# An attention and FFN kernel whose chain through two spare PSUM banks is laid over all eight slots of a step

## What was changed

The work on the two spare banks is put in another order: q, then k, of step k+1 in TensorE's slots 0 to 2, x2's transposes and the FFN of step k-2 in slots 2 to 4 (one pair a slot), v of step k+1 in slots 4 and 5, Wo of step k-1 in slots 6 and 7. The waits that hand the banks on are set to match. TensorE does the value products behind the next slot's scores instead of ahead of the shift. ScalarE does the take-out of the values last in a slot and takes q of step k+1 out in slots 0 and 2, k in 2 and 3; it norms x in slot 7 a step earlier than before, and x1 in slots 1 and 2. VectorE does the diagonal copies of v in groups of three and one, both transposes of v in slot 1, and the second residual in slot 0 of the next step. GpSimd's rests of q and k, roots and outputs move in the same way (not shown), as do the loads and spreads in the DMA queue; the semaphore of the stores is split by the step's parity. In the first two steps the order is mostly that of before. Two `outputs` of the last step but two go from GpSimd to VectorE in the ending.

```diff
@@ -678,32 +681,35 @@
 
             def step(at, done2, done, cur, nxt, slots=range(SLOTS)):
                 for s in slots:
-                    if done2 and s == 1:
-                        main_of_x2t(at.shift(-2), 0)
-                        main_of_x2t(at.shift(-2), 1)
-                    if done2 and s in (2, 3):
-                        ffn_out(at.shift(-2), s - 2)
-                    if nxt and s == (0 if done else 2):
+                    if done2 and s in (3, 4):
+                        main_of_x2t(at.shift(-2), s - 3)
+                    if done2 and s in (4, 5):
+                        ffn_out(at.shift(-2), s - 4)
+                    if nxt and not done and s == 2:
                         norm_x(at.shift(1))
-                    if nxt and s in (3, 4):
+                    if nxt and not done and s in (3, 4):
                         q_taken_out(at.shift(1), s - 3)
-                    if nxt and s in (4, 5):
-                        k_taken_out(at.shift(1), s - 4)
+                    if nxt and done and s == 2:
+                        q_taken_out(at.shift(1), 1)
+                    if nxt and s in ((2, 3) if done else (4, 5)):
+                        k_taken_out(at.shift(1), s - (2 if done else 4))
                     if nxt and s in (5, 6):
                         v_half_out(at.shift(1), s - 5)
-                    if cur:
-                        exp_bank(at, s)
+                    exp_bank(at, s)
+                    for st, q in lagged(s, TURN_LAG, cur, done, at):
+                        main_of_probs(st, q)
+                    window_bank(at, s)
                     for st, o in lagged_octet(s, TAKE_LAG, cur, done, at):
                         take_out(st, o)
-                    for st, q in lagged(s, TURN_LAG, cur, done, at):
-                        main_of_probs(st, q)
-                    if cur:
-                        window_bank(at, s)
-                    if done and s == 7:
-                        norm_x1(at.shift(-1), 0)
-                        norm_x1(at.shift(-1), 1)
+                    if nxt and done and s == 0:
+                        q_taken_out(at.shift(1), 0)
+                    if done2 and s in (1, 2):
+                        norm_x1(at.shift(-2), s - 1)
+                    if s == 7 and at.k + 2 < STEPS:
+                        norm_x(at.shift(2))
 
             def ending(last, prev):
+                ffn_out(prev.shift(-1), 1)
                 exp_bank(last, 5)
                 take_out(prev, 3)
                 main_of_probs(last, 1)
@@ -860,7 +866,7 @@
 
                 if not is_last(at):
                     if at.k > 1:
-                        dve.wait_ge(stored[pr], at.shift(-1).before(16))
+                        dve.wait_ge(stored[pr][at.par], 16 * (at.k // 2))
                 dve.scalar_tensor_tensor(x1_of(at, pr), out_bank(at, pr)[:, :], bo_sb[:, 0:1], xr_sb[:, pr, :],
                                          ALU.add, ALU.add).then_inc(x1_ready, 1)
 
@@ -876,7 +882,7 @@
                                   ALU.subtract).then_inc(ft_out, 1)
 
             def outputs(at, pr):
-                if at.k == STEPS - 2 and pr == 0:
+                if at.k == STEPS - 3 and pr == 0:
                     dve.wait_ge(out_ready, at.before(2))
                 dve.wait_ge(ff_out, at.after(2, pr))
                 dve.tensor_tensor(ff_of(at, pr), ff_of(at, pr), bias_sb[:, :], ALU.add).then_inc(ff_biased, 1)
@@ -915,32 +921,30 @@
 
             def step(at, done2, done, cur, nxt, slots=range(SLOTS)):
                 for s in slots:
-                    if cur:
-                        maxima(at, s)
-                    if cur and not done and s in (0, 1, 4):
+                    maxima(at, s)
+                    if not done and s in (0, 1, 4):
                         dequantise((1, 2, None, None, 3)[s])
-                    if done2 and s == 1:
-                        rest_of_x2t(at.shift(-2), 0)
-                        rest_of_x2t(at.shift(-2), 1)
-                    if cur and not done and s == 1:
+                    if done2 and s in (3, 4):
+                        rest_of_x2t(at.shift(-2), s - 3)
+                    if done2 and s == 0:
+                        residual(at.shift(-2), 1)
+                        moments_x1(at.shift(-2), 1)
+                    if not done and s == 1:
                         moments_x(at.shift(1))
-                    if cur and s == (3 if done else 5) and at.k + 2 < STEPS:
+                    if s == (3 if done else 5) and at.k + 2 < STEPS:
                         moments_x(at.shift(2))
-                    if cur and s == 5:
-                        v_diagonals(at, 1, range(0, 2))
+                    if done and s == 1:
+                        turn_v(at, 0)
+                        turn_v(at, 1)
                     if nxt and s in (5, 6):
                         rest_of_v(at.shift(1), s - 5)
-                    if done and s == 0:
-                        v_diagonals(at.shift(-1), 1, range(2, NB))
-                    if done and s == 1:
-                        turn_v(at, 1)
-                    if cur and s in (2, 4):
-                        v_diagonals(at, 0, range(s - 2, s))
-                    if done and s in (6, 7):
-                        residual(at.shift(-1), s - 6)
-                        moments_x1(at.shift(-1), s - 6)
-                    if nxt and s == 7:
-                        turn_v(at.shift(1), 0)
+                    if s in (2, 4):
+                        v_diagonals(at, 0, range(0, 3) if s == 2 else range(3, NB))
+                    if s in (5, 7):
+                        v_diagonals(at, 1, range(0, 3) if s == 5 else range(3, NB))
+                    if done and s == 7:
+                        residual(at.shift(-1), 0)
+                        moments_x1(at.shift(-1), 0)
                     for st, o in lagged_octet(s, SUM_LAG, cur, done, at):
                         invert(st, o)
                     for st, q in lagged(s, REST_LAG, cur, done, at):
@@ -978,6 +982,8 @@
                 rest_of_probs(last, 5)
                 rest_of_probs(last, 6)
                 rest_of_probs(last, 7)
+                outputs(prev.shift(-1), 0)
+                outputs(prev.shift(-1), 1)
                 rest_of_x2t(prev, 0)
                 rest_of_x2t(prev, 1)
                 for pr in range(PAIRS):
@@ -1070,10 +1076,10 @@
 
             def bank_free(at, pr):
 
-                if at.k > 0:
+                if at.k > 2:
+                    pe.wait_ge(x1_ready, at.shift(-3).after(2, pr))
+                elif at.k > 0:
                     pe.wait_ge(v_rest, at.shift(-1).after(2, pr))
-                if at.k > 2:
-                    pe.wait_ge(ff_out, at.shift(-3).after(2, pr))
 
             def project_q(at, pr):
                 pe.wait_ge(xn_ready, at.after(2, pr))
@@ -1093,7 +1099,9 @@
 
             def project_v(at, half):
 
-                if at.k > 0:
+                if at.k > 2:
+                    pe.wait_ge(ff_out, at.shift(-3).after(2, half))
+                elif at.k > 0:
                     pe.wait_ge(k_out if half else q_out, at.after(2, 1))
                 else:
                     pe.wait_ge(k_rest if half else q_rest, 1)
@@ -1186,6 +1194,8 @@
 
             def turn_x2(at, pr):
                 pe.wait_ge(x2_ready, at.after(2, pr))
+                if at.k + 3 < STEPS:
+                    pe.wait_ge(k_out if pr else q_out, at.shift(3).after(2, 1))
                 for c in range(KC):
                     last = pe.transpose(out_bank(at, pr)[:, c * P:(c + 1) * P], x2_of(at, pr)[:, c * P:(c + 1) * P], ident[:, :])
                 last.then_inc(ft_done, 1)
@@ -1198,32 +1208,31 @@
                 last.then_inc(ff_done, 1)
 
             def step(at, done2, done, cur, nxt, slots=range(SLOTS)):
+                early = 0 if done else 2
                 for s in slots:
                     if cur and not done and s in (1, 2):
                         spread_groups(s + 1)
+                    shift_scores(at, s)
+                    for st, q in lagged(s, TURN_LAG, cur, done, at):
+                        turn_probs(st, q)
+                    if s < SLOTS - 1:
+                        scores(at, s + 1)
+                    elif nxt:
+                        scores(at.shift(1), 0)
                     for st, q in lagged(s, VALUE_LAG, cur, done, at):
                         values(st, q)
-                    if cur:
-                        shift_scores(at, s)
-                    for st, q in lagged(s, TURN_LAG, cur, done, at):
-                        turn_probs(st, q)
-                    if cur and s < SLOTS - 1:
-                        scores(at, s + 1)
-                    if done2 and s == 0:
-                        turn_x2(at.shift(-2), 0)
-                        turn_x2(at.shift(-2), 1)
-                    if nxt and s == SLOTS - 1:
-                        scores(at.shift(1), 0)
-                    if done2 and s in (1, 2):
```

(66 more changed lines are left out.)

## The program it belongs to

```python
def _xattn(x, cond, Wq, bq, Wk, bk, Wv, bv, Wo, bo):
    q, k, v = Wq x + bq, Wk cond + bk, Wv cond + bv      # 64x64 weights, (32, 64, 512)
    k_win, v_win = windows of 16 keys around each t      # padded 8 left, 7 right
    dots = einsum('bhdt,bhdtw->bhtw', qh, k_win) * scale
    attn = softmax(dots, axis=-1)
    return Wo einsum('bhtw,bhdtw->bhdt', attn, v_win) + bo

x = x + _xattn(layernorm(x), ctx_4096, ...)
x = x + (layernorm(x) @ dequantize(qweight, qzeros, scales, g_idx) + bias)   # 512 x 512
```

## Baseline

| | before |
|---|---|
| median of 3 runs | 331.21 us (329.22 to 331.63) |
| profiled execution, own time | 328.79 us |
| span of its profile | 327.0 us |
| mean granted TensorE clock | 0.963 of full |
| busy: TensorE / VectorE / ScalarE / GpSimd | 268.8 / 271.3 / 237.7 / 195.0 us |
| chain that ended last: PE / DVE / ACT / issue | 35% / 27% / 24% / 11% |

### One profiled run, no edit

How to read it: one execution, slowest core, us unless ns; L and a number is a source line. 1 busy time by engine, 2 the same in 40 slices (tenths; PEclk the granted TensorE clock), 3 DMA queues, 4 the chain that set the end, 5 groups by cost and what they waited for, 6 DMA issues and landing times.

```text
span 327.0 us, 9552 instructions
## 1 busy us (share of the span) xinstructions
PE 268.8 (82%) x3809; PEld 181.7 (56%) x3809; DVE 271.3 (83%) x492; ACT 237.7 (73%) x476; POOL 195.0 (60%) x162
## 2 busy tenths in 40 slices
PE   6936867798789987998789888998799789876984
PEld 2313445664666556556666456755655457745742
DVE  5699699996989698978989698969896789798665
ACT  4622774998597949797798959794979649754942
POOL 8700876468445795369635984479536945594310
PEclk9975788999999999999999999999999899999999
DMA  4896136614760277206760377126720627000403
GB/s 130 177 135 103 69 48 145 97 40 55 177 95 4 41 122 122 108 0 66 174 151 4 50 174 111 56 38 108 115 69 2 75 76 111 2 2 3 130 1 128
DMA packets 148420, 27.11 MB, mean 83 GB/s; under 512 B 135440, under 2 KB 139668, under 8 KB 148376
## 3 DMA queue, kind: packets, MB, share of 16 engines
q1 hardware_dynamic: 147512, 25.98, 41.2%
q10 hardware_dynamic: 864, 0.53, 0.9%
HBM read 13.91 MB, written 4.19 MB: 55 GB/s over the span
## 4 chain that ended last, share of the span: by engine, by line
PE 35%; DVE 27%; ACT 24%; issue 11%; DMA 1%; POOL 1%; SPq 0%; ACTq 0%; DVEq 0%; POOLq 0%
DVE v_diag L830 8%; PE ps_m L1182 7%; PE ps_o L1164 7%; ACT att L660 6%; PE ps_m L1196 4%; PE ps_s L1121 3%; ACT xn L539 3%; DVE v_parts L819 3%; PE ps_m L1084 3%; PE ps_m L1092 2%; ACT ps_s L640 2%; ACT probs L634 2%; DVE v_pairs L809 2%; PE ps_t L1146 2%; DVE pt L851 2%
## 5 line engine op out<-in xcount | busy, mean ns | idle before, releaser
L489 POOL TENSOR_TENSOR probs<-probs,inv_sum 128x1024 f32<-128x1024 f32 x32 | 61.6, 1926 | 55.2 <-DVE inv_sum L847 55.2
L1164 PEld LDWEIGHTS ps_o<-pt,v_diag 128*128 128x128 f16 x1488 | 49.3, 98 | 52.0 <-issue 30.1
L634 ACT ACTIVATE probs<-ps_s 128x512 f32<-128x512 f32 x64 | 38.3, 598 | 50.9 <-PE ps_s L1131 50.5
L830 DVE TENSOR_SCALAR v_diag<-v_parts,batch_of_row 128x2048 f16<-128x2048 f16 x64 | 60.9, 991 | 15.7 <-PE ps_o L1164 15.6
L1164 PE MATMUL ps_o<-pt,v_diag 128*128 128x64 f16 x1488 | 53.7, 193 | 24.6 <-DVE pt L851 17.2
L1121 PE MATMUL ps_s<-k_diag,q_diag 128*128 128x64 f16 x1536 | 58.3, 197 | 3.1 <-DMA q_diag<-q_parts 3.1
L1121 PEld LDWEIGHTS ps_s<-k_diag,q_diag 128*128 128x128 f16 x1536 | 56.4, 101 | 5.2 <-issue 4.4
L836 DVE TENSOR_REDUCE row_max<-ps_s 128x16 bf16<-128x512 f32 x64 | 43.3, 677 | 7.7 <-PE ps_s L1121 7.7
L483 POOL TENSOR_TENSOR half_sum<-probs 128x512 f32<-128x512 f32 x32 | 42.4, 1325 | 10.8 <-ACT probs L634 10.8
L660 ACT ACTIVATE att<-ps_o 32x256 f32<-32x256 f32 x124 | 46.0, 371 | 1.2
L851 DVE TENSOR_TENSOR pt<-ps_t,pt 128x512 f16<-128x512 f32 x62 | 40.2, 649 | 0.1
(11 more groups left out here) (132 smaller groups left out, 428.5 us busy)
## 6 DMA issues: line engine op xcount, KB each, us to landing
x_sb<-in_x SPq DMA_DIRECT2D x8, 512.0 KB, 3.7
c_sb<-in_ctx SPq DMA_DIRECT2D x8, 512.0 KB, 3.5
q_diag<-q_parts SPq DMA_DIRECT2D x128, 32.0 KB, 2.9
xr_sb<-in_x SPq DMA_DIRECT2D x8, 512.0 KB, 3.6
k_diag<-k_parts SPq DMA_DIRECT2D x28, 128.0 KB, 2.4
result<-x SPq DMA_DIRECT2D x14, 256.0 KB, 3.1
x<-in_L_ffn_qweight SPq DMA_DIRECT2D x4, 256.0 KB, 4.5
k_diag<-k_parts ACTq DMA_DIRECT2D x4, 128.0 KB, 5.0
```

The costliest lines, as they stand in the source:

```text
L489: pool.tensor_tensor(src, src, inv_sum[:, o % 2, :].unsqueeze(2).broadcast_to([P, CELLS, KB]), ALU.mult).then_inc(normed, 1)
L634: act.activation(bank_of_probs(k), ps_s[k % S_BANKS][:, :], ACT.Exp, scale=float(HD) ** -0.5).then_inc(exped, 1)
L830: op = dve.tensor_scalar(v_diag[:, :, blocks, :, b, :], src, batch_of_row[:, b:b + 1], None, ALU.mult)
L1164: last = pe.matmul(value_banks(at, q // 2)[:, q % 2, cell:cell + 64], v_diag[:, vp, 4 * q + j, half * HH:(half + 1) * HH, :, :] .rearrange ...
```

## A guess before measuring

No engine is full; the slot-by-slot order of hand-overs bounds the kernel. Saving 1.8 us a step less 0.3 for new waits gives about 9 us over six steps; less 1 in the ending, 8: 323.0 us, range 314 to 335.

## Measured

Change in run time: +9.3%.

| | before | after |
|---|---|---|
| median | 330.63 us (329.22 to 331.63, 4 runs) | 360.31 us (359.83 to 362.54, 4 runs) |
| ratio to before, as recorded (the two medians alone give 1.0898) | | 1.0934, 95% interval 1.0888 to 1.0981 |
| profiled execution: span | 327.0 us | 358.0 us |
| mean granted TensorE clock | 0.963 | 0.943 |
| a middle step, row maximum 0 to row maximum 0 | 35.56 us | 40.86 us |

The account below looks back on a forecast made before the run.

Parts of the forecast that it names:

- The step that failed: TensorE, middle steps: with value products behind the next scores, it no longer stands 2.6 us a step for VectorE's probabilities.
- the sum: Whole kernel: 1.8 us a step saved, 0.3 taken back, about 9 us over six steps, less 1 us at the end.
- 1.8 us a step: Middle steps: about 1.3 us of 2.6 saved in slot 5, about 0.5 of 1.1 at x2's transposes.
- VectorE's wait in slot 5: Diagonal value copies waiting 2.6 us for TensorE's value products: about 1.3 us of it saved, the rest staying.
- The wait at x2's transposes: Rest of x2's transposes waiting 1.1 us a step for ScalarE: about 0.5 us saved by spreading them over slots.
- the prediction's strongest way to the other side: ScalarE around slots 2 and 3: late exponentials, 1 us a step more, 2 in the ending, 339 us; slower overall 0.22.
- The ending: End of the kernel: two outputs moved to VectorE and one FFN take-out to ScalarE, allowed 1 us worse.

## Looking back

### Why the prediction was wrong

It forecast 323 us, 8 us less than before; the kernel took 360.3 against 330.6. A step is four batches in eight slots; the banks are two spare PSUM banks, and the shift is TensorE's subtraction of the row maxima from the scores.

**The main cause is the order inside a slot**: TensorE's value products behind the next scores, and ScalarE's take-outs last. With that order alone put back the kernel took 342.4 us, 17.9 less; with the diagonal copies put in twos as well, 333.2, where with the copies alone in twos it took 356.9, so that the order is worth 23.7 us there. Put into the kernel before by itself, it made 350.1 us of 328.9. The lower clock is not needed for it: at full clock and with copies in twos a middle step took 38.51 us with the new order and 35.18 with the old one, and with the banks as they were before 38.33 and 35.56.

**The step that failed** is the sentence that TensorE no longer stands 2.6 us a step for VectorE's probabilities. That wait did go, but the sum has no cost for moving the values, and I didn't ask what TensorE does in the time that they had filled. Ahead of the shift they are work that is ready, or nearly, while VectorE makes the row maximum for which the shift waits. Behind the scores, everything that TensorE does in a slot hangs on that maximum, and what VectorE waits for in the same slot comes at the end of TensorE's share. The two engines then take turns: TensorE's wait for row maxima rose from 6.0 to 45.7 us, its idle time ahead of the values fell from 24.6 to 4.5, some 20 us net. That is most of the 23.0 us by which TensorE's idle time grew; the other 8.0 of the 31.0 between the profiled spans (327.0 and 358.0 us) are the same matmuls taking longer. With the order put back the wait for row maxima was 6.3 us; with the new order put into the kernel before it was 27.7, and VectorE's copies waited 28.0 us for the values instead of 15.6. The obvious suspect in the trace, ScalarE's 43.6 us of waiting for the values before it may overwrite their buffer, was not the main cause: a third buffer took it away, and the time stayed at 361.4 us. That kernel ran at a lower clock, 0.90 against 0.94, which can hide 11.4 us at the most, by an estimate from TensorE's busy time.

**The diagonal copies in threes** weren't in the sum at all. VectorE makes four copies of v, one a batch, for each half of a step; the change groups them as three and one instead of two and two. In slot 5 they stand between a wait for TensorE's values and the next row maximum; three of them, which take 3.44 us of the chain of waits, leave TensorE idle for 4.49 us, two of them for 3.40. With the order inside a slot put back TensorE's gap there was 3.15 us with threes and 1.95 with twos. With the order inside a slot put back, making them twos again took the kernel from 342.4 to 333.2 us; in the new order it took it from 360.3 to 356.9 only.

**The clock** wasn't in the sum either. In the changed kernel each middle step has 3.81 us at a granted clock of 0.55 behind that gap, which hold 2.06 us of work at full clock: 1.75 us a step, a third of the 5.3 us by which the step grew. The Trainium skill's page "TensorE: Matmul & The Clock Gate", in its section on HAM oscillation, tells of such a pattern: bursts of matmuls between waits, each starting at the lower clock. There the waits are for DMA. The trace of the changed kernel agrees, with 0.55 or 0.56 behind the gap in each of steps 2 to 6; with the banks alone only every other step shows it.

**The banks over eight slots** were given 1.8 us a step, from the waits in slot 5 and at x2's transposes. They are worth 0.38 at full clock: with the order inside a slot and the grouping of the copies both put back, so that the banks' new order was left alone, a step took 35.18 us instead of 35.56. Every other step had a stretch at half clock and took 36.82, so that in the mean nothing was gained. VectorE's wait in slot 5 didn't halve, as I had it: in the changed kernel VectorE waits 1.5 us there for ScalarE to take v out and then 0.6 for the values, instead of 2.6 for the values. The wait at x2's transposes grew from 1.1 us a step to 3.7 in the changed kernel and was still 3.0 with the banks alone, since ScalarE takes q and k out between the norm of x1 and x2's copy. A crowded ScalarE in slots 2 and 3 was the prediction's strongest way to the other side, at 339 us. It is there, but with the banks alone the kernel took 333.2 us, 0.7% over the kernel before.

**The ending** was given 1 us. From the start of step 7 it took 61.25 us against 56.90, and 60.9 with the banks alone, so about 4 us belong to the banks' order and its changed ending. The granted clock there was 0.97 instead of 1.00 in both. Which part of the change costs the 4 us wasn't tried.

### What to carry to other kernels

On an engine that works in program order, work that is ready belongs in front of an instruction that must wait for another engine, even if it sometimes waits a little itself; before such work is moved behind the wait, ask what fills the gap that it leaves. Where two engines hand to each other every slot, look at the longest chain from one hand-over to the next, and keep bulk work out of the stretch between a wait and the result that the partner stands for. A long wait in the list is not yet a cause: the buffer that removed 43.6 us of waits here left the time as it was. And look at the clock before such a run is believed: here it fell along with the wait.

### What the runs showed of the hardware

A gap on TensorE cost more than its own length: 4.49 us of it were followed by 3.81 us at a granted clock of 0.55. With the banks alone the same step took 35.18 us at a clock of 1.00 and 36.82 at 0.95, in turns, from one and the same program order and with a gap of 1.94 or 1.95 us in slot 5 in either; and in the run with the values alone put ahead again, four executions of one kernel fell into 347.3 us at 0.946 and 352.6 to 352.7 at 0.922. So a kernel with such gaps need not repeat its time from step to step, or from one execution to the next.

The diagonal copies and GpSimd's additions took longer side by side. In slot 5 of the changed kernel (step 3) three copies took 4.13 us, 1.38 each; a copy in the slot before, with no instruction on GpSimd beside it, took 0.75, as did the median copy of the kernel before (0.745). GpSimd's timeline in that stretch (start, us, instruction):

```profile
159.01 1.16 POOL L477 TENSOR_TENSOR ff<-ff,bias_sb 128x512 f16<-128x512 f16 x1
160.25 1.15 POOL L479 TENSOR_TENSOR x<-x,ff 128x512 f32<-128x512 f32 x1
161.37 1.72 POOL L486 TENSOR_TENSOR half_sum<-probs 128x512 f32<-128x512 f32 x1
163.05 1.60 POOL L477 TENSOR_TENSOR ff<-ff,bias_sb 128x512 f16<-128x512 f16 x1
164.73 1.48 POOL L479 TENSOR_TENSOR x<-x,ff 128x512 f32<-128x512 f32 x1
```

The copies ran from 161.07 to 165.20. The same addition of the bias takes 1.16 us ahead of them and 1.60 among them. In the new order the third copy lengthens TensorE's gap in that slot by 1.09 us (3.40 to 4.49), more than the 0.745 of a copy by itself. The Trainium skill's page "SBUF — State Buffer", in the section "SBUF: two separate sides", says that VectorE in some of its modes and GpSimd take turns at one pair of ports; the trace shows both engines slower side by side, which agrees, but no run here took GpSimd's work away to prove it.
